# Reordering VectorE's, GpSimd's and ScalarE's queues at five places of a two-layer block, with fewer filler matmuls

## The chip, the cores and the metric

One core of a Trainium2 chip runs the whole program. The metric is the device time of one execution in microseconds (us); the kernel before took 265.34 us, the median of three runs (264.55 to 266.07).

The engines are TensorE (PE in the profile, its weight loads PEld), VectorE (DVE), ScalarE (ACT), GpSimd (POOL) and SyncE (SP), which only issues DMAs here. Each works through a queue of its own in order. They meet through semaphores alone: an instruction or a wait that isn't yet allowed to go on holds all that stands behind it in the same queue.

## The reference, cut to what matters

x is (4, 256, 256), float32. Two layers follow one another; the second begins with a conditioning path.

```python
# layer 0
scale, shift = split(cond @ W_emb + b_emb)
xn = rms_norm(x, g_norm) * (1 + scale) + shift
q, k, v = heads(xn @ W_qkv)                      # 16 heads of 16
o = softmax(rms_norm(q) @ rms_norm(k).T / 4) @ v
y = o + o @ W_out
qy = round(y / sx)                               # sx = max|y| / 127, w1 and w2 quantised by channel
h = gelu(qy @ q(w1).T * (sx * s1) + b1)
qh = round(h / sh)                               # sh = max|h| / 127
x = x + (qh @ q(w2).T * (sh * s2) + b2)
# layer 1
br = x.reshape(4, 8, 32, 256).sum(2)             # blocks of 32 tokens
keys = rms_norm(br @ Wk.T) * rms_weight
attn = softmax(keys @ query)                     # over the 8 blocks of a batch
x2 = layernorm(x + (attn @ br) @ Wo.T) * ln_gamma + ln_beta
z = x2 @ ternary(W_syn).T + b_syn
hidden = where(z >= (102nd largest of the row), relu(z), 0)
x = x + layernorm(x2 + hidden @ ternary(W_out).T + b_out) * gamma + beta
```

## The kernel before

Everything stays in SBUF: x is eight tiles of 128 tokens by 256 features (T = 8, two to a batch), and each weight is loaded once in the first 30 us. Each engine has one function with its queue written out by hand, and nothing reorders it. The stages follow one another, since the two quantisations need a maximum over everything and the block softmax needs all tokens.

*Start.* ScalarE computes the sum of squares of each x batch (`rms_x(b)`, L637), VectorE scales (L812), TensorE transposes (L1250), ScalarE evacuates with scale and shift (`evac_xT`, L630, which needs VectorE's `mod_ready`), and TensorE projects tile by tile (`project`, L1260). ScalarE's queue is rms_x(0), rms_x(1), evac_xT(0), rms_x(2), rms_x(3), then a loop over tiles whose first turn ends with evac_xT(1).

*Attention.* For 32 units u (a batch and a pair of heads) TensorE makes scores (L1289), ScalarE exponentiates (L666), TensorE weighs v (L1304). Batch b of the result is moved out of PSUM by VectorE (`move_o`, L916, two halves per batch), turned by TensorE (`tokens_first`, L1321, which needs both halves of its batch), normalised by VectorE (`norm_o`, L922), turned back (L1334) and put through the output projection (L1342), which needs `out_weights` (L909, which adds the identity to W_out). In the same queue VectorE prepares the quantised weights: `scales` (L870: a maximum over w1 or w2, then a tensor_scalar and a reciprocal) releases GpSimd's multiplications of w1 (L475) and w2 (L478); `weight_sum` (L880) sums the magnitudes of a ternary weight; `scale_diagonals` (L952) makes two diagonal matrices for a product much later (L1405). TensorE's order is fixed: after unit 9 it does scores(10), then tokens_first(0), then scores(11).

*GELU quantisation.* ScalarE writes eight tiles `hid[:, f]` of 128x1024. VectorE takes their maximum and `sx_inv` (L989). Then each tile is scaled with the rounding constant added (first step) and the constant taken off into float16 `hq` (second step). Both steps are GpSimd's for f = 2 and 6 (`POOL_F`, L503); for f = 1, 3, 5, 7 the first is ScalarE's (`ACT_F`, L731) and the second VectorE's; both are VectorE's for 0 and 4 (L1017), 0 in two halves. TensorE multiplies tile f into all eight outputs for f below F2_LATE = 5 in order of f, then, once all tiles are there, the last three tiles output by output (L1445). VectorE scales each output and adds it to x + b2 with GpSimd's help (L1030, L508), which gives x1.

*Block softmax.* TensorE sums blocks (L1466) and makes the keys (L1478); ScalarE squares them; GpSimd computes `rk` (L512) and then adds beta to all eight x1 tiles (x1b, L513, which is needed only in the last step of the kernel, L581 and L1229). VectorE multiplies the score (L1050), TensorE turns it into a row (L1482), VectorE and ScalarE make `attn` (L1053 to L1059), TensorE broadcasts it (L1486), VectorE makes `att` (L1062 to L1067), TensorE projects it (L1491), VectorE adds it to x1 and takes the statistics (`ln1_stats`, L1070), and GpSimd's `ln1(b)` (L534) makes the reciprocal standard deviation, for batch 0 when two tiles are through.

*Fillers.* `keep_warm(n, bank)` (L1233) puts n matmuls of 128x128x512 in float16 into a bank that nobody reads. 17 of them stand between the key product and the output product of the block softmax (8, 6 and 3).

Of the kernel before, what the change touches and what calls it, by code (L numbers as in the profile page):

```python
# [19 lines left out]
ALU = mybir.AluOpType  # L20
# [4 lines left out]
B, S, D = 4, 256, 256  # L25
T = B * S // P
# [43 lines left out]
def build(nc, x, cols, rows, w_emb, w_qkv, w_out, w1, w2, wk_t, wo_t, wsyn_t, wout_t, out):  # L70
    ctx = ExitStack()
    with ctx:
# [256 lines left out]
        hq_pool = sem("hq_pool")  # L329
# [56 lines left out]
        POOL_F = (2, 6)  # L386
        F2_LATE = 5
        ACT_F = (1, 3, 5, 7)
# [34 lines left out]
        def _(pool):  # L423
# [79 lines left out]
            pool.wait_ge(sx_ready, 2)  # L503
            for f in POOL_F:
                step(pool.tensor_scalar(hid[:, f, :], hid[:, f, :], sx_inv[:, 1:2], ROUND, ALU.mult, ALU.add))  # L505
                pool.tensor_scalar(hq[:, f, :], hid[:, f, :], 1.0, -ROUND, ALU.mult, ALU.add).then_inc(hq_pool, 1)

# [4 lines left out]
            rstd(rk[:, :], kms[:, :], kss[:, :], 1.0 / D, 1e-6).then_inc(keys_rstd, 1)  # L512
            for t in range(T):  # L513
                pool.tensor_tensor(x1b[:, t, :], x1[:, t, :], r("beta"), ALU.add).then_inc(x1b_ready, 1)
# [114 lines left out]
        def _(act):  # L629
# [29 lines left out]
            rms_x(1)  # L659
            act.wait_ge(mod_ready, 1)  # L660
            evac_xT(0)
            for b in range(2, B):
                rms_x(b)
# [137 lines left out]
        def _(dve):  # L801
# [157 lines left out]
            out_weights()  # L959
            scales(w2s, ld_w2, s2, s2i, w2_inv)  # L960
            move_o(0)
            scale_diagonals()
            weight_sum(0, wsyn, ld_syn)
            move_o(1)
            for b in range(B):
# [51 lines left out]
            for f in range(FT):  # L1017
                if f in POOL_F:
                    continue
# [9 lines left out]
            step(dve.tensor_scalar(scale2[:, :], s2row[:, :], sx[:, 1:2], None, ALU.mult))  # L1029
            for t in range(T):  # L1030
                dve.wait_ge(f2_ready, t // TPB + 1)
                dve.tensor_tensor(xr[:, t, :], bank(4 + t // TPB)[:, D * (t % TPB):D * (t % TPB) + D], scale2[:, :],
                                  ALU.mult).then_inc(f2_scaled, 1)
                if t % 2:
                    dve.wait_ge(f2_scaled, t + 1)
                    dve.tensor_tensor(x1[:, t, :], xr[:, t, :], xb2[:, t, :], ALU.add).then_inc(x1_odd, 1)
# [195 lines left out]
        def _(pe):  # L1232
# [204 lines left out]
            of_pool = of_dve = 0  # L1437
# [7 lines left out]
            for f in range(FT):  # L1445
                if f in POOL_F:
                    of_pool += 1
                    pe.wait_ge(hq_pool, of_pool)
                else:
                    of_dve += 1  # L1450
                    pe.wait_ge(hq_dve, of_dve)
# [28 lines left out]
            keep_warm(8, 3)  # L1480
# [3 lines left out]
            keep_warm(6, 3)  # L1484
# [3 lines left out]
            keep_warm(3, 3)  # L1488
# [161 lines left out]
```

## Time and profile before

| | |
|---|---|
| Median of three runs | 265.34 us |
| Lowest, highest | 264.55, 266.07 us |
| Profiled execution, span from first to last instruction | 264.8 us |
| Busy: TensorE | 210.0 us, 79% |
| Busy: VectorE | 184.9 us, 70% |
| Busy: GpSimd | 149.5 us, 56% |
| Busy: ScalarE | 148.2 us, 56% |
| Mean granted TensorE clock | 0.927 of full |

No separate device time stands with the profiled execution, so its span is what the median is held against.

How to read it: the page first gives the busy time of each engine, then the span in 40 slices of 6.6 us. Each digit is the busy share in tenths, and PEclk is the clock that TensorE was granted, 9 being full and 5 half (2.4 and 1.2 GHz).

```profile
PE   6899997844999989786699198889498898478850
...
DVE  2269986997387647798945829873909787739763
ACT  4488779960576841595600001585895978694110
POOL 6027778450000699402422903499698698878885
PEclk9999999995799999999689959999779999889996
```

Then come the chain of work that ended last, followed back from the last instruction, and groups of instructions by line. The trace also answers with a timeline by engine, with busy times by window, and with all instructions of one line; a timeline's row has the start, the duration from there to the end of the last of its instructions, and in brackets the idle time before it and what ended that.

### The profile page before, as it was taken

The page shows a single profiled execution, that of the slowest core. Times are in us where ns is not written, and L with a number is a line of the kernel's source. Part 1 is how long each engine was busy: PE and PEld are TensorE (multiplying, and loading weights), DVE is VectorE, ACT ScalarE, POOL GpSimd, SP SyncE. Part 2 cuts the span into 40 slices and gives each one's busy share as a digit, 9 for nine tenths or more (in the row PEclk, how much of TensorE's full clock was granted, in tenths as well). Part 3 has the DMA queues.
Part 4 walks back from the last instruction along what each step waited for, and adds up shares of the span by engine and source line. Part 5 has one row for each costly group of instructions (what it writes and reads, how often), then busy time and mean ns, then how long its engine had stood idle before and what let it go on. Part 6 is the DMA issues. An engine that isn't in the chain of part 4 may idle for free.

```text
span 264.8 us, 3896 instructions
## 1 busy us (share of the span) xinstructions
PE 210.0 (79%) x1364; PEld 123.8 (47%) x1364; DVE 184.9 (70%) x325; ACT 148.2 (56%) x230; POOL 149.5 (56%) x266
## 2 busy tenths in 40 slices
PE   6899997844999989786699198889498898478850
PEld 2556664313545456222487054444135575366540
DVE  2269986997387647798945829873909787739763
ACT  4488779960576841595600001585895978694110
POOL 6027778450000699402422903499698698878885
PEclk9999999995799999999689959999779999889996
DMA  5999200000000000000000000000000000000101
GB/s 132 392 371 380 80 1 1 2 2 0 0 2 2 0 2 0 0 0 0 2 1 0 0 2 0 0 1 2 0 0 1 1 2 0 20 20 2 42 23 56
DMA packets 6676, 10.25 MB, mean 39 GB/s; under 512 B 640, under 2 KB 5504, under 8 KB 6528
## 3 DMA queue, kind: packets, MB, share of 16 engines
q1 hardware_dynamic: 6656, 9.99, 10.9%
q8 instruction: 11, 0.18, 0.3%
q14 instruction: 9, 0.07, 0.1%
HBM read 8.94 MB, written 1.05 MB: 38 GB/s over the span
## 4 chain that ended last, share of the span: by engine, by line
PE 34%; POOL 27%; DVE 18%; issue 8%; ACT 8%; DMA 3%; SPq 1%; POOLq 0%; ACTq 0%; DVEq 0%
POOL ne L549 7%; PE banks L1267 5%; PE banks L1315 5%; PE banks L1236 3%; PE banks L1441 3%; POOL nt L551 3%; PE banks L1347 3%; POOL rs L430 3%; DMA xs<-in_x 3%; PE banks L1299 3%; PE banks L1271 2%; ACT stacks L726 2%; POOL xb L524 2%; POOL xb L519 2%; POOL late L581 2%
## 5 line engine op out<-in xcount | busy, mean ns | idle before, releaser
L767 ACT ACTIVATE early<-vaug,nt 128x1024 bf16<-128x1024 f32 x40 | 45.7, 1144 | 14.7 <-POOL nt L551 7.9
L1236 PE MATMUL banks<-ident_h 128*128 128x512 f16 x178 | 48.7, 414 | 3.5 <-DVE ident_h L806 2.2
L669 ACT ACTIVATE probs<-banks,nbound 128x1024 f32<-128x1024 f32 x32 | 34.3, 1122 | 17.0 <-PE banks L1299 16.7
L1236 PEld LDWEIGHTS banks<-ident_h 128*128 128x128 f16 x178 | 18.1, 107 | 24.0 <-issue 6.6
L1568 PE MATMUL banks<-wfin,probs 128*128 128x256 f32 x96 | 23.6, 403 | 4.1 <-ACT probs L775 4.1
L1568 PEld LDWEIGHTS banks<-wfin,probs 128*128 128x128 f32 x96 | 18.9, 202 | 7.3 <-issue 3.2
L549 POOL TENSOR_SCALAR ne<-signs,na,nb 128x1 f32<-128x1 f32 x32 | 19.4, 608 | 1.7 <-ACT early L767 1.6
L1315 PE MATMUL banks<-probs,vaug 128*32 128x256 f32 x256 | 18.0, 401 | 0.2 <-ACT probs L669 0.2
L1267 PE MATMUL banks<-wqkv,xnT 128*128 128x512 f32 x32 | 15.4, 603 | 1.3 <-ACT xnT L634 1.3
L1299 PE MATMUL banks<-stacks 64*128 64x256 f16 x128 | 13.2, 285 | 2.6 <-ACT probs L669 1.4
L1125 DVE SCALAR_TENSOR_TENSOR w1s<-vaug,tpos 128x1024 f32<-128x1024 f32 x8 | 10.2, 1280 | 7.0 <-POOL tpos L556 7.0
L1168 DVE SCALAR_TENSOR_TENSOR probs<-vaug,thresh 128x1024 f32<-128x1024 f32 x8 | 10.9, 1404 | 3.8 <-DVE flag L1145 2.6
L1520 PE MATMUL banks<-tsyn,w1q 128*128 128x512 f16 x32 | 13.1, 410 | 0.0
L1520 PE MATMUL banks<-tsyn,w2q 128*128 128x512 f16 x32 | 13.1, 410 | 0.0
L461 POOL TENSOR_TENSOR early<-early,ggt 128x256 f32<-128x256 f32 x8 | 5.8, 729 | 12.1 <-DVE early L864 11.9
L1441 PE MATMUL banks<-w2qT,early 128*128 128x256 f16 x64 | 10.2, 331 | 3.1 <-DVE early L1028 3.1
L482 POOL PARTITION_ALL_REDUCE wtot<-wsum x1 | 0.4, 410 | 21.5 <-DVE wsum L882 21.5
L429 POOL TENSOR_SCALAR ve<-mv 128x1 f32<-128x1 f32 (+1 forms) x12 | 4.1, 340 | 14.1 <-DVE mv L1075 13.4
L1330 PE MATMUL banks<-ident,late 128*128 128x128 f32 x32 | 5.3, 317 | 8.6 <-DVE late L920 8.6
L505 POOL TENSOR_SCALAR stacks<-stacks,sx_inv 128x1024 f32<-128x1024 f32 x2 | 2.7, 1340 | 14.9 <-DVE sx_inv L996 14.9
L841 DVE TENSOR_TENSOR early<-early 128x512 f16<-128x512 f32 x8 | 8.0, 1002 | 4.1 <-ACT early L699 3.9
L1548 PE MATMUL banks<-ident,probs 128*128 128x128 f32 x64 | 8.5, 276 | 3.0 <-DVE probs L1168 1.4
(214 smaller groups left out, 522.0 us busy)
## 6 DMA issues: line engine op xcount, KB each, us to landing
row<-in_rows SPq DMA_DIRECT2D x1, 1536.0 KB, 10.8
xs<-in_x SPq DMA_DIRECT2D x4, 256.0 KB, 7.4
w1s<-in_w SPq DMA_DIRECT2D x1, 1024.0 KB, 12.8
w2s<-in_w SPq DMA_DIRECT2D x1, 1024.0 KB, 9.8
wsyn<-in_wsyn_t SPq DMA_DIRECT2D x1, 1024.0 KB, 11.4
wfin<-in_wout_t SPq DMA_DIRECT2D x1, 1024.0 KB, 13.8
out_x<-late SPq DMA_DIRECT2D x8, 128.0 KB, 1.7
wqkv<-in_w_qkv SPq DMA_DIRECT2D x1, 768.0 KB, 7.0
```

What stands on the lines that cost most here:

```text
L549: step(pool.tensor_scalar(ne[:, t:t + 1], signs[:, t, i:i + 1], na[:, t, i:i + 1], nb[:, t, i:i + 1], ALU.mult, ALU.add))
L669: nc.scalar.activation(probs[:, u % 4, :], pairs[u % 2][:, :], ACT.Exp, bias=nbound[:, 0:1], scale=DH ** -0.5 / QK_SCALE ** 2).then_inc(ex ...
L767: nc.scalar.activation(junk[len(counts) % 2], zp[:, t % 4, :], ACT.Sign, bias=nt[:, t, i:i + 1], accum_out=signs[:, t, i:i + 1]).then_inc( ...
L1125: step(dve.scalar_tensor_tensor(out=below, in0=z, scalar=tpos[:, t:t + 1], in1=z, op0=ALU.is_le, op1=ALU.mult))
L1168: dve.scalar_tensor_tensor(out=hidden[:, t % 2, :], in0=z, scalar=thresh[:, t:t + 1], in1=z, op0=ALU.is_ge, op1=ALU.mult).then_inc(hid_rea ...
L1236: nc.tensor.matmul(bank(bk), ident_h[:, :], ident_h[:, :].unsqueeze(1).broadcast_to([P, 4, P]), start=True, stop=True)
L1267: ins = nc.tensor.matmul(bank(1 + i), xnT[:, k, P * t:P * t + P], wqkv[:, k, 0:2 * D], start=(k == 0), stop=(k == KD - 1))
L1299: ins = nc.tensor.matmul(pairs[u % 2][:, at:at + S], kT[rows_, a, S * b + P * k:S * b + P * k + P], qT[rows_, a, S * b:S * b + S], start=T ...
L1315: ins = nc.tensor.matmul(bank(4 + q % 2)[32 * j:32 * j + 32, S * (g % 2):S * (g % 2) + S], vaug[:, TPB * b + k, 4 * (g % 4) + j, :], probs ...
L1441: return nc.tensor.matmul(bank(4 + t // TPB)[:, D * (t % TPB):D * (t % TPB) + D], hq[:, f, P * t:P * t + P], w2qT[:, f, :], start=(f == 0 ...
L1520: ins = nc.tensor.matmul(pairs[t % 2][:, cols_], part[:, k, P * t:P * t + P], tsyn[:, k, cols_], start=False, stop=(k == KD - 1 and part i ...
L1568: ins = nc.tensor.matmul(bank(6 + t % 2)[:, 0:D], hT[:, t % 2, P * f:P * f + P], tfin[:, f, :], start=(f == 0), stop=(f == FT - 1))
```

## The change

It touches five places.

1. ScalarE's rms_x(1) moves behind evac_xT(0).
2. VectorE's out_weights() and scale_diagonals() move from between the attention moves to behind move_o(1).
3. In the GELU quantisation GpSimd has no tiles; f = 6 gets its first step from ScalarE and its second from VectorE, f = 2 both from VectorE. VectorE's queue then waits for `xb2_ready`, which it got from GpSimd's order before.
4. GpSimd adds beta to x1 (x1b) only after `attn_ready`.
5. The fillers of the block softmax go from 8, 6, 3 to 4, 3, 2.

```diff
--- before.py
+++ after.py
@@ -326,7 +326,6 @@
         yq_ready = sem("yq_ready")
         f1_ready = sem("f1_ready")
         gelu_done = sem("gelu_done")
-        hq_pool = sem("hq_pool")
         h_scaled = sem("h_scaled")
         hq_dve = sem("hq_dve")
         f2_ready = sem("f2_ready")
@@ -383,9 +382,8 @@
         stored = [sem("stored0"), sem("stored1")]
 
         N_CONST = 5
-        POOL_F = (2, 6)
         F2_LATE = 5
-        ACT_F = (1, 3, 5, 7)
+        ACT_F = (1, 3, 5, 6, 7)
         steps = {"pool": 0, "dve": 0}
 
         def chain(eng, which, s, ins):
@@ -500,16 +498,12 @@
                                row[0:B * BLK, ROWS["query"][0]:ROWS["query"][1]], ALU.mult).then_inc(lnbo_ready, 1)
 
 
-            pool.wait_ge(sx_ready, 2)
-            for f in POOL_F:
-                step(pool.tensor_scalar(hid[:, f, :], hid[:, f, :], sx_inv[:, 1:2], ROUND, ALU.mult, ALU.add))
-                pool.tensor_scalar(hq[:, f, :], hid[:, f, :], 1.0, -ROUND, ALU.mult, ALU.add).then_inc(hq_pool, 1)
-
             for t in range(0, T, 2):
                 pool.wait_ge(f2_scaled, t + 1)
                 pool.tensor_tensor(x1[:, t, :], xr[:, t, :], xb2[:, t, :], ALU.add).then_inc(x1_even, 1)
             pool.wait_ge(keys_sq, 1)
             rstd(rk[:, :], kms[:, :], kss[:, :], 1.0 / D, 1e-6).then_inc(keys_rstd, 1)
+            pool.wait_ge(attn_ready, 1)
             for t in range(T):
                 pool.tensor_tensor(x1b[:, t, :], x1[:, t, :], r("beta"), ALU.add).then_inc(x1b_ready, 1)
 
@@ -656,10 +650,9 @@
             act.wait_ge(consts, 2)
             load_table(ACT.Sqrt)
             rms_x(0)
-            rms_x(1)
             act.wait_ge(mod_ready, 1)
             evac_xT(0)
-            for b in range(2, B):
+            for b in range(1, B):
                 rms_x(b)
             def exponentiate(u):
 
@@ -956,12 +949,12 @@
 
             scales(w1s, ld_w1, s1, s1i, w1_inv)
             move_qT(T - 1)
-            out_weights()
             scales(w2s, ld_w2, s2, s2i, w2_inv)
             move_o(0)
-            scale_diagonals()
             weight_sum(0, wsyn, ld_syn)
             move_o(1)
+            out_weights()
+            scale_diagonals()
             for b in range(B):
                 norm_o(TPB * b)
                 norm_o(TPB * b + 1)
@@ -1015,8 +1008,6 @@
             dve.wait_ge(s2row_moved, 1)
             scaled = 0
             for f in range(FT):
-                if f in POOL_F:
-                    continue
                 if f in ACT_F:
                     scaled += 1
                     dve.wait_ge(h_scaled, scaled)
@@ -1027,6 +1018,7 @@
                                                ALU.add))
                     dve.tensor_scalar(hq[:, f, cols_], hid[:, f, cols_], -ROUND, None, ALU.add).then_inc(hq_dve, 1)
             step(dve.tensor_scalar(scale2[:, :], s2row[:, :], sx[:, 1:2], None, ALU.mult))
+            dve.wait_ge(xb2_ready, T)
             for t in range(T):
                 dve.wait_ge(f2_ready, t // TPB + 1)
                 dve.tensor_tensor(xr[:, t, :], bank(4 + t // TPB)[:, D * (t % TPB):D * (t % TPB) + D], scale2[:, :],
@@ -1434,7 +1426,7 @@
             spread_max(1)
             keep_warm(6, 1)
             pe.wait_ge(s2row_moved, 1)
-            of_pool = of_dve = 0
+            of_dve = 0
 
             def ffn2(f, t):
 
@@ -1443,12 +1435,8 @@
                                         start=(f == 0 and t % TPB == 0), stop=(f == FT - 1), skip_group_check=True)
 
             for f in range(FT):
-                if f in POOL_F:
-                    of_pool += 1
-                    pe.wait_ge(hq_pool, of_pool)
-                else:
-                    of_dve += 1
-                    pe.wait_ge(hq_dve, of_dve)
+                of_dve += 1
+                pe.wait_ge(hq_dve, of_dve)
                 if f < F2_LATE:
                     for t in range(T):
                         if f == 0 and t == T // 2:
@@ -1477,15 +1465,15 @@
             for k in range(KD):
                 ins = nc.tensor.matmul(bank(1)[0:B * BLK, 0:D], brT[:, k, :], wk[:, k, :], start=(k == 0), stop=(k == KD - 1))
             ins.then_inc(keys_ready, 1)
-            keep_warm(8, 3)
+            keep_warm(4, 3)
             pe.wait_ge(score_ready, 1)
             nc.tensor.matmul(bank(2)[0:1, 0:B * BLK], score[:, :], ident[0:B * BLK, 0:B * BLK], start=True,
                              stop=True).then_inc(score_row, 1)
-            keep_warm(6, 3)
+            keep_warm(3, 3)
             pe.wait_ge(attn_ready, 1)
             nc.tensor.matmul(bank(2)[:, 64:64 + B * BLK], ones[0:1, :], attn[:, :, :].rearrange("p b n -> p (b n)"),
                              start=True, stop=True).then_inc(attn_all, 1)
-            keep_warm(3, 3)
+            keep_warm(2, 3)
             pe.wait_ge(att_ready, 1)
             pe.wait_ge(ld_wo, 16)
             for b in range(B):
```

## Rows read from the trace of the kernel before

**Rows 1.** The page: chain that ended last, shares of the span by engine.

```profile
PE 34%; POOL 27%; DVE 18%; issue 8%; ACT 8%; DMA 3%; SPq 1%; POOLq 0%; ACTq 0%; DVEq 0%
```

**Rows 2.** Timeline (start, duration, engine, line, count, [idle before <-releaser]), start.

```profile
9.73 1.67 PE L1236 MATMUL banks<-ident_h 128*128 128x512 f16 x7
...
12.70 1.96 PE L1267 MATMUL banks<-wqkv,xnT 128*128 128x512 f32 x4 [1.30 <-ACT xnT L634]
...
18.37 1.88 PE L1267 MATMUL banks<-wqkv,xnT 128*128 128x512 f32 x4
...
16.50 1.00 ACT L634 ACTIVATE xnT<-banks,mod_b,mod_a 128x256 f32<-128x256 f32 x2
```

**Rows 3.** Timeline of TensorE: tokens_first of three batches.

```profile
63.02 1.97 PE L1330 MATMUL banks<-ident,late 128*128 128x128 f32 x8 [6.80 <-DVE late L920]
...
77.03 1.09 PE L1330 MATMUL banks<-ident,late 128*128 128x128 f32 x8 [0.48 <-DVE late L920]
...
88.24 1.09 PE L1330 MATMUL banks<-ident,late 128*128 128x128 f32 x8 [0.49 <-DVE late L920]
```

**Rows 4.** Timeline of VectorE and GpSimd, 46 to 63 us.

```profile
49.50 0.64 DVE L834 COPY stacks<-banks 128x1024 f16<-128x1024 f16 x1
...
50.05 3.56 DVE L913 TENSOR_TENSOR wout<-wout,ident 128x128 f32<-128x128 f32 x2
...
53.54 2.27 DVE L872 TENSOR_REDUCE s<-w2s 128x2 f32<-128x2048 f32 x1
...
56.72 3.45 DVE L954 TENSOR_SCALAR early<-ident,s 128x128 f32<-128x128 f32 x2
...
62.29 0.68 DVE L920 COPY late<-banks 128x512 f32<-128x512 f32 x1
...
49.66 3.60 POOL L475 TENSOR_TENSOR w1s<-w1s,s1i 128x2048 f32<-128x2048 f32 x1 [3.87 <-DVE s1i L874]
```

**Rows 5.** Timeline of VectorE, ScalarE and TensorE, 123 to 137 us.

```profile
123.82 0.49 DVE L1026 TENSOR_SCALAR stacks<-stacks,sx_inv 128x512 f32<-128x512 f32 x1
...
129.97 0.74 DVE L1026 TENSOR_SCALAR stacks<-stacks,sx_inv 128x1024 f32<-128x1024 f32 x1
...
130.75 1.90 DVE L1028 TENSOR_SCALAR early<-stacks 128x1024 f16<-128x1024 f32 x3
...
136.19 0.76 DVE L1032 TENSOR_TENSOR xr<-banks,ggt 128x256 f32<-128x256 f32 x2 [3.29 <-PE banks L1441]
...
123.82 4.63 ACT L732 ACTIVATE stacks<-stacks,round_col,sx_inv 128x1024 f32<-128x1024 f32 x4 [2.98 <-DVE sx_inv L996]
...
129.51 8.54 PE L1441 MATMUL banks<-w2qT,early 128*128 128x256 f16 x56 [0.41 <-DVE early L1028]
```

**Rows 6.** Timeline of GpSimd and VectorE, 146 to 161 us.

```profile
146.43 5.47 POOL L514 TENSOR_TENSOR wsyn<-xs,row 128x256 f32<-128x256 f32 x8
...
160.66 0.19 POOL L429 TENSOR_SCALAR ve<-mv 128x2 f32<-128x2 f32 x1 [8.75 <-DVE mv L1075]
...
146.54 5.37 DVE L1050 TENSOR_TENSOR score<-raw,rk 32x1 f32<-32x1 f32 x1 [1.13 <-POOL rk L430]
...
153.36 0.18 DVE L1059 TENSOR_TENSOR attn<-sexp,srec 1x32 f32<-1x32 f32 x1
...
155.50 0.29 DVE L1063 TENSOR_TENSOR prod<-brT,banks 128x32 f32<-128x32 f32 x2 [1.96 <-PE banks L1486]
```

**Rows 7.** One line's instructions, L853: duration in ns min/median/max.

```profile
L853 DVE TENSOR_REDUCE ssq<-early x8: 674/683/686, 15.6 to 40.3; 128x32 f32<-128x512 f32 x8
```

**Rows 8.** Windows A:B: length, busy us (instructions) of each engine, PEclk, DMA, GB/s.

```profile
28.00:42.00 14.00, 13.46 (x101) 9.00 (x99) 11.81 (x20) 11.05 (x22) 9.99 (x13) 1.00 0.01 4
...
63.00:69.00 6.00, 5.98 (x38) 3.23 (x40) 2.50 (x5) 2.13 (x2) 0.00 (x0) 0.50 0.00 0
...
128.00:134.00 6.00, 5.52 (x26) 3.61 (x27) 4.88 (x8) 1.94 (x3) 0.91 (x1) 0.50 0.00 0
...
176.00:256.00 80.00, 65.59 (x333) 42.09 (x332) 56.48 (x100) 54.01 (x91) 67.61 (x137) 0.94 0.03 9
```

## The prediction, made before the changed kernel was run

> **What bounds the kernel now.** I read the chain that ended last first [rows 1]: it is spread over TensorE (34%), GpSimd (27%), VectorE (18%) and ScalarE (8%). No engine bounds the whole; the kernel is a string of stages, and each has to be read by itself. So I followed the chain in order of time and looked for pieces in which one engine works while the other three wait, and then for what that engine was doing. Four places touched by the change show this.
>
> First, the start: TensorE's first projection at 12.70 waits for ScalarE, which evacuates the first transposed x only after it has squared the second x batch [rows 2]. Second, between 56 and 63 us TensorE is idle for 6.80 us and released by VectorE's copy of the first attention batch [rows 3]; VectorE is full all that time, and two of its jobs there, L913 and L954, last 3.56 and 3.45 us for two 128x128 instructions each [rows 4]. Third, from 123.8 us TensorE waits piece by piece for quantised GELU tiles, and VectorE's next job (the scaling of the second FFN product) starts at 136.19 [rows 5]. Fourth, VectorE's product of 32 scores takes 5.37 us, exactly beside GpSimd's eight x1b additions, 5.47 us [rows 6].
>
> These two groups [rows 4, 6] show one mechanism: a VectorE instruction whose operands all lie in SBUF and which either reads two of them or is a float32 tensor_scalar stands until GpSimd's run ends (GpSimd's multiplication ends at 49.66 + 3.60 = 53.26, the two L913 instructions at 53.61). A copy out of PSUM beside the same multiplication took its ordinary time (0.64 us, against 0.68 us with GpSimd idle), and the eight reductions of L853 all took 674 to 686 ns, although GpSimd is busy 9.99 of the 14 us in which half of them lie [rows 4, 7, 8].
>
> **Part A, the start (rms_x(1) behind evac_xT(0)).** TensorE's seven fillers end at 9.73 + 1.67 = 11.40 us, so its first projection could start up to 1.30 us earlier [rows 2]. But ScalarE still owes three rms_x groups before the t loop, and so it reaches the next evacuation at 16.50, ending 17.50, as before. TensorE can't start the projection of tile 2 before that; now it starts at 18.37 [rows 2], so at about 17.6 instead of 18.37: 0.7 us. VectorE's and ScalarE's norm work of tile 1 runs beside it and can eat part. I take 0.6, bounds 0 and 1.3. The moved group issues no DMA.
>
> **Part B, the first attention batch (out_weights and scale_diagonals behind move_o(1)).** VectorE's queue after the change: the copy of qT ends at 50.1; the reduction of w2s takes 2.3 us (to 52.4), unharmed by GpSimd if what the eight short ones show holds for it; the small tensor_scalar of L873 is of the kind that stands, until 53.3; the reciprocal follows, 53.6; move_o(0), 0.6 us, to 54.2; the reduction of wsyn, 2.27 us (same shape as that of w2s), to 56.4; move_o(1), 0.68 us, ready at 57.1. It is ready at 62.97 now [rows 4]: 5.9 us. If L873 is too small to be held, 0.4 more, since move_o(1) needs the products before TensorE's idle time, which began at 56.22. If the long reductions are held by GpSimd after all, move_o(1) waits for the w2s multiplication (53.7 to 57.3) and 2.3 us of reduction: 59.6 to 60.2, so only 2.9 us. I take 5.9.
>
> What lies behind the moved work: the two out_weights and two diagonal instructions, about 0.28 us each (the rest of their time was the stand), now lie between move_o(1) and norm_o(0): 1.1 us, while TensorE transposes the same tile; norm_o(0) can start some 0.7 us after the transposes begin, so about 0.4 us late, covered by the time to the next transposes, which TensorE reaches only after a product. Their own users (the output projection, the diagonal product at 105 us) come later. Cost nothing; without that cover 0.4.
>
> Then the clock. TensorE's granted clock in 63 to 69 us is 0.50, 1.2 instead of 2.4 GHz, after 6.8 us of idleness [rows 8], and the first eight transposes take 1.97 us against 1.09 in the next batch. From tokens_first(0) to tokens_first(1) are 14.01 us, from there to the next 11.21 [rows 3]. With an idle time of under 1 us the clock should stay at 2.4 GHz, and the first batch take what the second takes: 2.8 us. Bounds 0 and 2.8. Part B: 5.9 + 2.8 = 8.7.
>
> A rule of the Trainium skill bears on the reductions. In the rows, those of 512 elements were not slowed. VectorE: DVE Perf Modes, section on the perf-mode tier table, says that tensor_reduce has only the one-element mode, and GPSIMD Engine Reference, section Key points, puts contention only to two-port modes and two SBUF inputs. By that rule Part B is worth its 8.7; no row here shows a long reduction beside a long GpSimd run, and without the rule the bound of 2.9 stays for the first term.
>
> **Part C, GELU quantisation (GpSimd's two tiles to VectorE and ScalarE).** I count VectorE's queue from 123.82. Free of GpSimd, scaling of 1024 elements takes 0.78 us from start to start (129.97 to 130.75) and the second step 0.61; a half tile 0.52 and 0.33, from the first instruction's 0.49 and the same rates [rows 5]. Two halves: 1.7 us, 125.5. f=1: 0.6, 126.1. f=2: 1.4, 127.5. f=3: 0.6, 128.1. f=4: 1.4, 129.5. f=5, 6, 7: 1.8, 131.4. ScalarE's five tiles at 4.63 / 4 = 1.16 us end at 129.6 and are never late. So the last tile comes at 131.4; now it comes at 130.75 + 1.90 = 132.65 [rows 5]: only 1.3 us. The larger part is TensorE: now it gets 8 of its 64 products before 129.51, and runs at clock 0.50 in 128 to 134 [rows 5, 8]. With tiles arriving about every 0.9 us it has the first 40 products done by 130.5, needs 6 more after 131.4 (0.11 us each at full clock: 56 took 8.54 us, of which the first 4.5 ran at half; 8.54 - 4.5 / 2 = 6.3 full us / 56) and VectorE starts its scaling at 132.3 instead of 136.19: 3.9 us. If the clock falls as now, the 46 products take 0.22 each, from 126.2 on with short waits: 134.4, so 1.8 us. The two tiles removed from GpSimd cost it nothing; the additional wait for xb2 asks for something that was ready some 30 us before.
>
> **Part D, block softmax (x1b behind attn_ready, eight fillers fewer).** L1050 takes about 0.18 us, as L1059 of the same size does, instead of 5.37: 5.2 us [rows 6]. Behind it the six fillers at half clock held the next product: attn was ready at 153.54 and its broadcast reached VectorE at 155.50 [rows 6]; with three at full clock the wait shrinks to 0.7: 1.3 us. Behind it two fillers at full clock instead of three at half (0.24 each at full clock, by the first row of the start: 1.67 / 7; so 0.5 instead of 1.4, in part under VectorE's sum): 0.6, an estimate. So the output product would come 7.1 us earlier and, since its first four matmuls would run at full instead of half clock, the first statistics some 0.6 more, 7.7 (an estimate). But now x1b stands in GpSimd's queue ahead of ln1(0): from attn_ready (153.54 - 5.2 = 148.4) 5.5 us to 153.9, whereas the statistics would want GpSimd at 160.66 - 7.7 = 153.0. GpSimd becomes the end of this stage: 160.66 - 153.95 = 6.7 us. VectorE's work beside x1b reads PSUM or reduces, the kinds that went on undisturbed [rows 4, 7]; bn_stats isn't shown beside GpSimd. Bounds 5.0 (bn_stats held until 153.9, then one and a half tiles) and 7.2.
>
> **The sum** against the profiled span: 0.6 + 8.7 + 3.9 + 6.7 = 19.9; 264.8 - 19.9 = 244.9. The median of the three runs is 265.34, 0.5 above the span; so 245.4. The stages don't overlap, and what follows 172 us is only shifted.
>
> **The rivals.** (1) The clock falls anyway: TensorE still pauses between pieces in C and D, and D has 8 of 17 fillers less. For it speaks that it is at half from 128 to 134 now, though 8 products lie before 129.51 [rows 5, 8]; against it that TensorE would be busy 4.4 (40 x 0.11) of 6.6 us in C. It would cost 2.1 in C: 247.5. The Trainium skill, TensorE: Matmul & The Clock Gate, Part 1, says the same way that the half clock is the default and activity releases it; D's fewer fillers speak against the change by that rule, and by it the time would be that 247.5. (2) GpSimd holds the long reductions: 3.0 less in B, and with a longer idle time perhaps the 2.8 too: 248.4 to 251.2. (3) bn_stats is held by x1b: 1.7 less: 247.1. (4) The change doesn't bring what it says in A and in B's clock, because ScalarE's exponentials, which lose their head start, or its queue set the pace: 0.6 + 2.8 less: 248.8. (5) Slower than before: with fewer fillers TensorE enters the last stretch at 1.2 GHz and doesn't get out of it. TensorE is busy 65.6 of 80 us from 176 to 256 at clock 0.94 [rows 8]; each such us at half clock costs up to one, so beyond 20 us of it, about a third, the change loses; at half of it, 33 us, the time would be 245.4 + 33 = 278. Against it: fillers stand all along that stretch, and the change leaves them.
>
> **How the numbers follow.** The sum as it stands, 0.55 (own range 243.5 to 247); rival 1, 0.17; 2, 0.08; 3, 0.08; 4, 0.09; 5, 0.03. The low end is the sum plus A's and L873's bounds (1.1) and 1 us of run to run: 243.3. The high end takes in 1, 3, 4 and the first half of 2: 250.0. About 0.5% is what a measurement of this kernel can tell from no change; faster by more 0.95, within 0.02, slower 0.03.
>
> **What would show it.** In the new profile: TensorE's idle time ahead of the first tokens_first under 1.2 us and clock 1.00 in the 6 us behind it; L913 and L954 at under 0.6 us each; the two reductions still 2.27; the scaling of the second product 8.5 us behind sx_inv instead of 12.4; L1050 under 0.3; and ahead of ln1(0) GpSimd busy with x1b, not idle. What would make it wrong: an idle gap of the same size under another name right behind one that went, above all in front of move_o(1) or ln1(0).

## The result and the profile after

The changed kernel takes 247.22 us (median of four runs, 247.02 to 247.31), the kernel before 265.7 us (264.55 to 268.25). The ratio is 0.930, 95% interval 0.925 to 0.934: 18.5 us or 7.0% less. The forecast was 245.4 us, range 243.3 to 250.0.

The profiled execution of the changed kernel has a span of 245.5 us; the forecast for that span was 244.9. That same execution took 247.31 us as a whole, so 1.8 us lie around the span, and not the 0.5 that the prediction had taken from a profile and a median that belong to different executions. With 1.8 us around its span of 264.8, the profiled execution of the kernel before would be one of 266.6 us, 0.9 above its median (an estimate).

The head of the new page, with the busy times and the slices of TensorE's clock:

```profile
span 245.5 us, 3880 instructions
PE 200.2 (82%) x1356; PEld 118.4 (48%) x1356; DVE 174.3 (71%) x328; ACT 149.2 (61%) x231; POOL 144.2 (59%) x262
...
PEclk9999999999999999999999999998699999799996
```

The slices of TensorE's clock below 9 that stood in the first two thirds of the span are gone; those of the last stage stayed. These are the lines that answer to [rows 2], start, of the changed kernel (timeline, TensorE and ScalarE):

```profile
10.62 1.98 PE L1259 MATMUL banks<-wqkv,xnT 128*128 128x512 f32 x4 [0.34 <-DMA wqkv<-in_w_qkv]
...
17.81 1.96 PE L1259 MATMUL banks<-wqkv,xnT 128*128 128x512 f32 x4 [1.12 <-ACT xnT L628]
...
9.16 1.02 ACT L628 ACTIVATE xnT<-banks,mod_b,mod_a 128x256 f32<-128x256 f32 x2 [4.06 <-DVE mod_b L814]
11.31 0.42 ACT L634 ACTIVATE early<-xs 128x256 f32<-128x256 f32 x1 [1.13 <-DMA xs<-in_x]
...
16.50 1.00 ACT L628 ACTIVATE xnT<-banks,mod_b,mod_a 128x256 f32<-128x256 f32 x2
```

The evacuation ran from 9.16, and the first projection starts 2.1 us earlier than in [rows 2], released by the landing of its weights. Only about half of that is the change's: VectorE had the scale and shift ready at 9.12 here and at 10.25 in the trace of before, because TensorE's first twelve fillers took 4.44 us instead of 5.30. A second trace of the changed kernel, with 10.37 and 5.30, has the first projection at 11.57, 1.1 us earlier than in [rows 2]. The projection of tile 2 gains only 0.56 in both: it waits for the second evacuation, which still stands at 16.50. That is what was foreseen. What was not: the second x batch landed at 11.31 here and at 10.41 in the trace of before (see the experiments).

To [rows 3, 4] answer these (TensorE, then VectorE, then GpSimd):

```profile
56.71 1.09 PE L1322 MATMUL banks<-ident,late 128*128 128x128 f32 x8 [0.69 <-DVE late L913]
...
67.92 1.09 PE L1322 MATMUL banks<-ident,late 128*128 128x128 f32 x8 [0.49 <-DVE late L913]
...
46.66 2.27 DVE L865 TENSOR_REDUCE s<-w1s 128x8 f32<-128x2048 f32 x1
...
49.84 2.28 DVE L865 TENSOR_REDUCE s<-w2s 128x2 f32<-128x2048 f32 x1
52.15 0.92 DVE L866 TENSOR_SCALAR s<-s 128x2 f32<-128x2 f32 x1
...
53.19 0.67 DVE L913 COPY late<-banks 128x512 f32<-128x512 f32 x1
53.78 2.28 DVE L875 TENSOR_REDUCE wsum<-wsyn 128x1 f32<-128x2048 f32 x1
55.97 0.68 DVE L913 COPY late<-banks 128x512 f32<-128x512 f32 x1
56.57 0.73 DVE L906 TENSOR_TENSOR wout<-wout,ident 128x128 f32<-128x128 f32 x2
57.22 0.47 DVE L947 TENSOR_SCALAR early<-ident,s 128x128 f32<-128x128 f32 x2
...
49.45 3.60 POOL L473 TENSOR_TENSOR w1s<-w1s,s1i 128x2048 f32<-128x2048 f32 x1 [3.87 <-DVE s1i L867]
53.35 3.60 POOL L476 TENSOR_TENSOR w2s<-w2s,s2i 128x2048 f32<-128x2048 f32 x1 [0.30 <-DVE s2i L867]
```

TensorE's idle time is 0.69 instead of 6.80 us, its eight transposes take 1.09 instead of 1.97, and from the first tokens_first to the second are 11.21 instead of 14.01 us. VectorE's rows show each part of the mechanism: two reductions of 2.28 us ran undisturbed inside GpSimd's multiplications; so did a copy out of PSUM (the one at 55.97); the tiny tensor_scalar of 128x2 elements, 0.17 us elsewhere, stood for 0.92, until GpSimd's first multiplication ended at 53.05.

To [rows 5] and [rows 6] answer:

```profile
115.17 0.49 DVE L1017 TENSOR_SCALAR stacks<-stacks,sx_inv 128x512 f32<-128x512 f32 x1
...
120.27 2.50 DVE L1019 TENSOR_SCALAR early<-stacks 128x1024 f16<-128x1024 f32 x4
...
123.86 0.83 DVE L1024 TENSOR_TENSOR xr<-banks,ggt 128x256 f32<-128x256 f32 x2 [0.83 <-PE banks L1433]
...
134.18 0.15 DVE L1042 TENSOR_TENSOR score<-raw,rk 32x1 f32<-32x1 f32 x1 [1.13 <-POOL rk L428]
...
135.99 5.50 POOL L508 TENSOR_TENSOR wsyn<-xs,row 128x256 f32<-128x256 f32 x8 [1.91 <-DVE attn L1051]
141.58 0.19 POOL L427 TENSOR_SCALAR ve<-mv 128x2 f32<-128x2 f32 x1
```

The last tile comes 7.60 us behind the start of the first step (8.83 before), the scaling 8.69 us (12.37 before). The score takes 0.15 us instead of 5.37. ln1(0) follows x1b without an idle bracket: GpSimd is the end of this stage.

### The profile page after: what moved, and what is told of

Read it like the earlier page. It is cut to its first block, busy times and chain, and to the rows that moved or that the text cites. A ratio compares the mean times of both kernels' runs of the same rounds, so it can differ in the third digit from the quotient of the medians.

```text
span 245.5 us, 3880 instructions
## 1 busy us (share of the span) xinstructions
PE 200.2 (82%) x1356; PEld 118.4 (48%) x1356; DVE 174.3 (71%) x328; ACT 149.2 (61%) x231; POOL 144.2 (59%) x262
## 2 busy tenths in 40 slices
DMA packets 6676, 10.25 MB, mean 42 GB/s; under 512 B 640, under 2 KB 5504, under 8 KB 6528
## 3 DMA queue, kind: packets, MB, share of 16 engines
HBM read 8.94 MB, written 1.05 MB: 41 GB/s over the span
## 4 chain that ended last, share of the span: by engine, by line
POOL 31%; PE 27%; DVE 17%; issue 10%; ACT 10%; DMA 3%; SPq 1%; POOLq 0%; ACTq 0%; DVEq 0%
POOL ne L543 7%; PE banks L1307 5%; POOL nt L545 3%; DMA xs<-in_x 3%; PE banks L1339 3%; POOL rs L428 3%; PE banks L1259 3%; PE banks L1291 3%; ACT stacks L719 2%; POOL xb L518 2%; POOL xb L513 2%; POOL late L575 2%; POOL late L569 2%; DVE early L1019 2%; POOL wsyn L508 2%
## 5 line engine op out<-in xcount | busy, mean ns | idle before, releaser
L1228 PE MATMUL banks<-ident_h 128*128 128x512 f16 x170 | 44.1, 396 | 3.4 <-DVE ident_h L799 2.2
L1228 PEld LDWEIGHTS banks<-ident_h 128*128 128x128 f16 x170 | 16.9, 105 | 21.7 <-issue 4.6
L503 POOL TENSOR_TENSOR xs<-xr,xb 128x256 f32<-128x256 f32 x4 | 2.9, 725 | 26.1 <-DVE xr L1024 26.1
L1307 PE MATMUL banks<-probs,vaug 128*32 128x256 f32 x256 | 17.1, 385 | 0.2 <-ACT probs L662 0.2
L1291 PE MATMUL banks<-stacks 64*128 64x256 f16 x128 | 12.6, 274 | 2.4 <-ACT probs L662 1.4
L719 ACT ACTIVATE stacks<-banks,col,sc 128x1024 f32<-128x1024 f32 x8 | 9.2, 1200 | 3.3 <-PE banks L1421 3.2
L834 DVE TENSOR_TENSOR early<-early 128x512 f16<-128x512 f32 x8 | 8.7, 1082 | 3.5 <-ACT early L692 3.4
L484 POOL TENSOR_TENSOR xb<-xs,row 128x256 f32<-128x256 f32 x8 | 6.5, 847 | 7.2 <-issue 7.2
L467 POOL TENSOR_TENSOR early<-early 128x512 f16<-128x512 f32 x8 | 10.2, 1276 | 0.7
L545 POOL TENSOR_TENSOR nt<-nt,ne 128x1 f32<-128x1 f32 x32 | 9.0, 281 | 2.7
```

Of the source, the lines that this page charges most:

```text
L545: ins = pool.tensor_tensor(nt[:, t, i + 1:i + 2], nt[:, t, i:i + 1], ne[:, t:t + 1], ALU.add)
L719: nc.scalar.activation(hid[:, f, :], pairs[f % 2][:, :], ACT.Gelu, bias=col[:, COLS["b1"][0] + f:COLS["b1"][0] + f + 1], scale=sc1[:, f:f ...
L1228: nc.tensor.matmul(bank(bk), ident_h[:, :], ident_h[:, :].unsqueeze(1).broadcast_to([P, 4, P]), start=True, stop=True)
L1291: ins = nc.tensor.matmul(pairs[u % 2][:, at:at + S], kT[rows_, a, S * b + P * k:S * b + P * k + P], qT[rows_, a, S * b:S * b + S], start=T ...
L1307: ins = nc.tensor.matmul(bank(4 + q % 2)[32 * j:32 * j + 32, S * (g % 2):S * (g % 2) + S], vaug[:, TPB * b + k, 4 * (g % 4) + j, :], probs ...
```

## Experiments

Times between two events of the same trace are used wherever possible, because the kernel before moves by 4 us from execution to execution (263.98 to 268.41 in 31 of them), and its median moves too: on one and the same chip it was 267.97 us beside A to D alone (seven executions) and 265.99 us later (those 31). The changed kernel hardly moves.

**One part at a time.** Each part was made alone on the kernel before; the diffs are those parts of the diff that stands ahead of the prediction. Part A alone (rms_x(1) behind evac_xT(0)):

> The kernel before with the start's reordering alone (rms_x(1) behind evac_xT(0)). Theory, parts are separate stages and ScalarE's queue gives the first microsecond back: TensorE's first projection starts some 1 to 2 us earlier, but the projection of tile 2 only about 0.6 us earlier and VectorE's reduction over w1 at 46.7 instead of 46.9 us; the whole time falls by 0.2 us or nothing measurable. Rival, the start stays ahead: the whole time falls by 1.3 us.

Part B alone (out_weights and scale_diagonals moved):

> The kernel before with out_weights and scale_diagonals behind move_o(1) alone. Theory: 8.7 to 8.9 us less, 6.1 of it ahead of the first tokens_first and 2.8 in the batch behind it, whose clock is 1.00 instead of 0.50. Up to 0.5 us of it may be lost ahead of the first FFN product, if GpSimd's bias preparation ends later against the other engines. Rival, the parts work only together: under 7 us.

Part C alone (GELU tiles of GpSimd to ScalarE and VectorE):

> The kernel before with the GELU quantisation's change alone. Theory: 3.7 us less; the last hq tile comes 7.6 us behind sx_inv instead of 8.8, and the clock stays at 1.00 in those 8 us, so that VectorE's first scaling starts 8.7 us behind sx_inv instead of 12.4. Rival, the clock owes that to the earlier parts: 1.3 to 1.8 us less.

Part D alone (x1b behind attn_ready, fillers 4, 3, 2):

> The kernel before with x1b behind attn_ready and 8 fillers fewer. Theory: 6.7 us less, L1050 at 0.15 us, and ln1(0) released by GpSimd's own x1b and not by VectorE's statistics. Rival, the stage depends on the clock that the other parts keep: under 6 us.

| kernel | median us | ratio to before, 95% | the part's own stretch | that stretch in the trace of before |
|---|---|---|---|---|
| A alone | 264.49 | 0.987 (0.980 to 0.995) | start to the reduction over w1 46.48 | 46.87 |
| B alone | 258.91 | 0.966 (0.958 to 0.975) | reduction over w1 to tokens_first(1) 21.26 | 30.16 |
| C alone | 262.57 | 0.980 (0.973 to 0.988) | sx_inv to scaling 8.89 | 12.57 |
| D alone | 261.24 | 0.974 (0.966 to 0.982) | score to ln1(0) 7.39 | 14.12 |

B, C and D gain in their own stretch alone what they gain there together: 8.90, 3.68 and 6.73 us, against 8.9, 3.7 and 6.7 between the two first traces. So they don't need each other. The ratios can't confirm it: the four gains add up to 9.2%, against 7.0% for the whole change, with intervals of 1.6 points each and a median of before that may have stood 2 us too high. Part D is two changes at once: the score's 5.2 us are the moved x1b, and how the other 1.5 us divide between the smaller number of fillers and the rest was not tested.

But B, C and D alone all had a bad start: their traces have the reduction over w1 at 50.46, 50.29 and 50.90 us, against 46.87 in the trace of before and 46.48 with A alone. And A alone gained 1.3%, not 0.1% (1.5 us, or 0.6%, against the later median of before). In its trace the first projection starts at 12.09, only 0.6 us earlier and not 1 to 2, because the seven fillers ahead of it took 2.86 us instead of 1.67. The expectation for A had missed something.

**What part A is worth.** The changed kernel with the start put back:

```diff
             rms_x(0)
+            rms_x(1)
             act.wait_ge(mod_ready, 1)
             evac_xT(0)
-            for b in range(1, B):
+            for b in range(2, B):
```

> The changed kernel with the start's reordering taken back. Theory, late x: in executions in which the second x batch lands a microsecond later than in the trace of before, ScalarE holds the evacuation, TensorE idles over 3 us, its clock falls to 0.50 and the first projection takes 3.75 us: 247.5 to 251.5 us, with a spread of over 1 us between runs, and a median 2 to 4 us above that of the changed kernel. Rival, the trace of before is typical: 0.2 us above the changed kernel, spread as there.

and the changed kernel again beside it:

> The changed kernel again, beside the next three on the same chip. Expected 247.2 us, its runs within 0.3 us of one another, since its first projection doesn't wait for the second x batch.

The changed kernel took 247.14 us (246.87 to 247.36, six runs), the one without A 249.72 (248.81 to 251.61): 2.6 us, with six times the spread (2.8 us against 0.5, where 0.3 had been expected of the changed kernel). TensorE and ScalarE in the trace of the one without A:

```profile
8.74 1.67 PE L1229 MATMUL banks<-ident_h 128*128 128x512 f16 x7
13.34 3.75 PE L1260 MATMUL banks<-wqkv,xnT 128*128 128x512 f32 x4 [2.93 <-ACT xnT L628]
...
22.06 1.88 PE L1260 MATMUL banks<-wqkv,xnT 128*128 128x512 f32 x4
...
11.05 0.42 ACT L634 ACTIVATE early<-xs 128x256 f32<-128x256 f32 x1 [5.74 <-DMA xs<-in_x]
```

and the window of 14 to 20 us (columns as in [rows 8]):

```profile
14.00:20.00 6.00, 6.00 (x14) 3.42 (x13) 2.75 (x9) 2.90 (x10) 0.00 (x0) 0.54 1.05 365
```

The second batch landed at 11.05 instead of 10.41. TensorE idled 2.93 us, and the first projection then took 3.75 us instead of 1.96, with the granted clock near half (0.54 over the window). Tile 2 was projected at 22.06 instead of 18.37. A lateness of 0.6 us had become 3.7.

The landing is only one half of this. In the trace of GpSimd held back (below), which has the old start too, the batch landed at 10.97, nearly as late:

```profile
13.26 1.96 PE L1268 MATMUL banks<-wqkv,xnT 128*128 128x512 f32 x4 [1.89 <-ACT xnT L635]
...
18.93 1.88 PE L1268 MATMUL banks<-wqkv,xnT 128*128 128x512 f32 x4
```

There TensorE's seven fillers ended at 11.37, not at 10.41 as without A. It idled 1.89 us instead of 2.93, the projection kept its 1.96 us, and tile 2 came 0.56 us later than in the trace of before: the lateness and no more. So the dear case needs a late batch and a TensorE that is through its fillers early; when it is through varies from execution to execution as well. Over all traces, the reduction over w1 stands between 46.87 and 51.12 us in the eight with the old start and the loads in their old order, and between 46.17 and 47.01 in the five with the new one.

To see the landing as a cause, the kernel before with the x batches loaded in the order 0, 2, 3, 1:

```diff
-            for b in range(B):
+            for b in (0, 2, 3, 1):
                 sp.dma_start(xs[:, TPB * b:TPB * b + TPB, :],
```

> The kernel before with the second x batch loaded last of the four. Theory: it lands over 12 us, the first projection starts at 13.5 us or later at clock 0.50 and takes 3.75 instead of 1.96 us, tile 2's projection comes at 22 us or later and not at 18.4, in every run: 268 to 270 us, and less spread than the kernel before. Rival, a late batch costs only its own lateness: 1 to 2 us.

It took 268.58 us (266.50 to 269.58), ratio 1.009 (1.005 to 1.013). The batch came at 12.60, by ScalarE's timeline, and the first projection at 14.88, by TensorE's:

```profile
14.88 3.75 PE L1267 MATMUL banks<-wqkv,xnT 128*128 128x512 f32 x4 [4.07 <-ACT xnT L634]
...
23.25 1.88 PE L1267 MATMUL banks<-wqkv,xnT 128*128 128x512 f32 x4
```

The numbers of the start are as expected, and they put the rival out: against the trace of before the batch is 2.19 us later, and the reduction over w1 4.48 us (51.35). The whole time can't do that alone: it is 2.6 us longer, with an interval of 1.2 to 3.4. And not every run lay in 268 to 270 us, nor is the spread small (3.1 us), so other stages vary too. The next experiment shows one of them.

**The clock behind the idle time.** The kernel before with fillers in the hole:

```diff
                     if d == 2:
+                        if b == 0:
+                            keep_warm(30, 7)
                         tokens_first(b)
```

> The kernel before, VectorE's order untouched, with 30 fillers (6.5 us at full clock) ahead of the first tokens_first, where TensorE idles for 6.8 us. Theory, the clock is a price of its own: tokens_first(0) still 15.4 to 16.2 us behind the reduction over w1 (VectorE sets it), the clock 1.00 in the 6 us behind it and the batch 11.2 instead of 14.0 us, 2.8 us less in all. Rival, the batch behind is long because VectorE's or ScalarE's work piles up: 14.0 us stay.

The rows of TensorE in its timeline, at the first two calls of tokens_first:

```profile
65.15 1.09 PE L1330 MATMUL banks<-ident,late 128*128 128x128 f32 x8 [0.21 <-DVE late L920]
...
76.36 1.09 PE L1330 MATMUL banks<-ident,late 128*128 128x128 f32 x8 [0.49 <-DVE late L920]
```

tokens_first(0) came 16.14 us behind the reduction over w1 (16.15 before), and the batch behind it took 11.21 us. The granted clock from 65 to 71 us was 1.00. So the half clock and nothing else made this batch long, as the prediction's 2.8 us had it. But the whole kernel gained only 1.2 us (264.79, ratio 0.996, 0.993 to 1.000). The other traces with the old order show a part of the reason: their first batch took 13.51, 13.00, 12.88, 13.05 and 12.76 us (A, C, D alone, late x, and more fillers in the quantisation, below), and only the trace of before 14.01, all of them behind 6.8 us of idle time. The price of the half clock was 1.6 to 2.3 us there; the trace of before had the dearest case. The interval of the ratio reaches to 2.0 us.

**The meeting, not the place in the queue.** The kernel before with VectorE's order untouched, and GpSimd's two multiplications held back:

```diff
+            pool.wait_ge(o_moved, 2)
             pool.wait_ge(w1_inv, 1)
```

> The kernel before, VectorE's order untouched, but GpSimd holds its multiplications of w1 and w2 until both halves of the first attention batch are moved. Theory, the price is the meeting of two engines and not the place in the queue: L913 and L954 take under 0.7 us each instead of 3.56 and 3.45, and the second move_o starts some 9.5 to 10 us behind the start of the reduction over w1 instead of 15.42; part of this is given back where the quantisation of w1 waits for GpSimd. Rival, these instructions are slow by themselves: 15.4 us stay.

VectorE's and GpSimd's rows:

```profile
50.59 0.48 DVE L914 TENSOR_TENSOR wout<-wout,ident 128x128 f32<-128x128 f32 x2
...
54.18 0.47 DVE L955 TENSOR_SCALAR early<-ident,s 128x128 f32<-128x128 f32 x2
...
56.76 0.68 DVE L921 COPY late<-banks 128x512 f32<-128x512 f32 x1
...
61.16 4.61 DVE L879 TENSOR_SCALAR w1q<-w1s 128x2048 f16<-128x2048 f32 x1 [1.63 <-POOL w1s L476]
...
57.52 3.60 POOL L476 TENSOR_TENSOR w1s<-w1s,s1i 128x2048 f32<-128x2048 f32 x1 [11.19 <-DVE late L921]
61.09 3.60 POOL L479 TENSOR_TENSOR w2s<-w2s,s2i 128x2048 f32<-128x2048 f32 x1
```

The two pairs took 0.48 and 0.47 us in their old place, and the second move_o started 9.35 us behind the reduction instead of 15.42. So the meeting was the price. Most of the gain went again at the next meeting: the quantisation of w1 waited 1.63 us for GpSimd's result, lost the race against the second multiplication, and stood 4.61 us; the first batch took 16.59 us. From the reduction over w1 to tokens_first(1) are 26.68 us, against 28.91 to 30.16 in the six traces in which VectorE's and GpSimd's order here is the old one and no fillers stand in the hole, and 21.26 in the changed kernel. In all 264.73 us, ratio 0.996 (0.993 to 1.000). The change under study is better because it moves VectorE's work behind the copy that TensorE waits for, to where GpSimd is nearly done, and not GpSimd's to where VectorE needs it.

**Tiles or clock in part C.** The kernel before with 15 more fillers between the pieces of the second product:

```diff
-            keep_warm(6, 1)
+            keep_warm(10, 1)
             pe.wait_ge(s2row_moved, 1)
...
                         if f == 0 and t == T // 2:
+                            keep_warm(8, 1)
                             of_dve += 1
...
                         ffn2(f, t)
+                    if f == 0:
+                        keep_warm(3, 1)
```

> The kernel before with 15 more fillers between the pieces of the GELU quantisation's product, GpSimd's tiles left. Theory: the last tile still comes 8.8 us behind sx_inv, but the clock stays at 1.00, and VectorE's first scaling starts 9.9 us behind sx_inv instead of 12.4: about 2.5 us of part C's 3.7 are the clock, 1.2 the tiles. Rival, the tiles are all of it: 12.4 stays.

VectorE's scaling, and the window of 131 to 137 us:

```profile
136.92 0.76 DVE L1032 TENSOR_TENSOR xr<-banks,ggt 128x256 f32<-128x256 f32 x2 [1.03 <-PE banks L1441]
```

```profile
131.00:137.00 6.00, 5.79 (x50) 4.65 (x50) 4.93 (x8) 1.94 (x3) 0.89 (x1) 1.00 0.00 0
```

The clock stayed at 1.00, the last tile came 8.8 us behind, as expected, and the scaling started 10.31 us behind sx_inv (10.11 behind the first step, where 9.9 had been expected). The traces of A, B and D alone, late x, fillers in the hole and GpSimd held back, all with the old quantisation, have 11.71 to 11.98, and only the trace of before 12.57. Of part C's gain, 1.4 us (10.31 to 8.89) are the tiles, and 1.4 to 2.3 the clock. This trace is of the longest of the ten executions, 265.83 us; its reduction over w1 stood at 51.12, so it had the dear start, ahead of this stretch. The kernel took 263.98 us, ratio 0.991 (0.987 to 0.995): 2.0 us, where 2.5 were expected from the dearest case.

**What the changed kernel leaves.** Two pieces of its trace point to more: GpSimd is the end of the block softmax, though it idles 3.87 us ahead of the key's square; and two VectorE instructions behind the first sx_inv take 1.26 and 1.10 us, beside the last part of GpSimd's bias preparation. Both are meetings in GpSimd's queue. First move, on the changed kernel:

```diff
+            pool.wait_ge(x1_even, T // 2)
+            pool.wait_ge(x1_odd, 2)
+            for t in range(4):
+                pool.tensor_tensor(x1b[:, t, :], x1[:, t, :], r("beta"), ALU.add).then_inc(x1b_ready, 1)
             pool.wait_ge(keys_sq, 1)
...
             pool.wait_ge(attn_ready, 1)
-            for t in range(T):
+            pool.wait_ge(x1_odd, T // 2)
+            for t in range(4, T):
```

> The first of these two moves alone. Theory: 0.95 us less than the changed kernel, 246.3; the additions of the first half run from 129.4 to 132.2 us of its trace, beside copies out of PSUM. Rival, VectorE's two-input product L1037 at 132.6 is held by them: nothing gained.

It took 246.24 us (245.57 to 247.45), 0.9 less than the changed kernel beside it by the medians, though two of its six runs (247.17 and 247.45) lie within that kernel's range or above it. In its trace the score to ln1(0) take 6.22 us instead of 7.40, and the four additions end at 132.28, before VectorE's two-input product at 132.66, which keeps its 0.41 us. The second move added to it:

```diff
             for j in range(3):
+                if j == 2:
+                    pool.wait_ge(gelu_done, 1)
                 step(pool.tensor_scalar(bsyn3[32 * j:32 * j + 32, :], bs[32 * j:32 * j + 32, :], 1.0, 1.0, ALU.mult,
```

> The changed kernel with two more moves in GpSimd's queue: four of the eight x1b additions ahead of the wait for the keys (GpSimd idles there), and the last third of the bias preparation behind the first GELU tile. Theory: ln1(0) is then released by VectorE's statistics, 0.95 us less; the two VectorE instructions behind the first sx_inv take 0.8 and 0.7 instead of 1.26 and 1.10, 0.8 us less; together 1.7 us less than the changed kernel, 245.5. Rival: both only move idle time (the first block product or the scaling waits for GpSimd instead): 247.2 or above.

It took 245.26 us (244.77 to 246.71), 1.9 less than the changed kernel, ratio to the kernel before 0.923 (0.919 to 0.928). The rows (VectorE, then GpSimd):

```profile
97.99 0.75 DVE L1001 TENSOR_SCALAR xnT<-xnT,sx_inv 128x1024 f32<-128x1024 f32 x1
98.78 0.69 DVE L1002 TENSOR_SCALAR wqkv<-xnT 128x1024 f16<-128x1024 f32 x1
...
128.02 2.83 POOL L509 TENSOR_TENSOR wsyn<-xs,row 128x256 f32<-128x256 f32 x4
...
134.58 2.77 POOL L515 TENSOR_TENSOR wsyn<-xs,row 128x256 f32<-128x256 f32 x4 [1.91 <-DVE attn L1058]
139.00 0.19 POOL L427 TENSOR_SCALAR ve<-mv 128x2 f32<-128x2 f32 x1 [1.65 <-DVE mv L1074]
```

The instructions took 0.75 and 0.69 us, and GpSimd idled 1.65 us ahead of ln1(0), which VectorE's statistics now release. All six runs of this version are faster than all six of the changed kernel beside it.

## Why the prediction was right, and where it was off

*What bounds the kernel.* Right: the stages are separate, and B, C and D each took from their own stretch alone what they took there together.

*Part A.* The working was right for the execution that it looked at: 0.56 us at tile 2, and 0.2 at the reduction over w1 (46.87 to 46.66), where 0.6 stood. The step that failed is its bound of 1.3 us. It treated the landing of the second x batch as fixed, and so the sum missed that the old order can turn a late landing, behind fillers that end early, into idleness and half clock. Measured over runs the part is worth 2.6 us.

*Part B.* First term 5.9, measured 6.1 (15.42 to 9.31 us from the reduction to the second move_o). The queue came out as worked: reductions at 2.28, L873's instruction held, move_o(1) 9.31 us behind the reduction against a forecast 9.5. The pairs of out_weights and scale_diagonals took 0.73 and 0.47 us behind it (the first a little over the 0.6 that was named, since GpSimd's multiplication of w2 ran until 56.95), and cost TensorE nothing: its batch takes the same 11.21 us as the next. The 0.73 us are outside the sign that asked for under 0.6. Second term, the clock, 2.8: right against the trace of before, 1.6 to 2.3 against others. Rival 2 (long reductions held) is refuted by the two rows of 2.28 us, rival 4 by the batch of 11.21.

*A term that wasn't in the sum.* From sx_inv to the first FFN product the changed kernel takes 3.47 us and not 3.04: the scaling behind sx_inv met the end of GpSimd's bias preparation and took 1.26 us instead of 0.81. That preparation follows an all-reduce behind which GpSimd was silent for 7.16 us here and 6.69 in the trace of before. It isn't the change's doing: in the nine traces built on the kernel before the same stretch takes 3.02 to 3.66 us, and 3.24 in the second trace of the changed kernel. The run that moves the preparation away has 2.57. The sum took the stretches between its four parts as unchanged, and that leaves out that a queue with a delay of its own meets the others elsewhere each time.

*Part C.* 3.9 forecast, 3.7 measured. The last tile came at 7.60 us, as worked (131.4 - 123.8 = 7.6); the clock stayed at 1.00. Rival 1, the fallen clock, didn't occur, neither here nor in the block softmax with its nine fillers (1.00 from 134 to 141 us). Its price has a slip in the count: 46 products at 0.22 us from 126.2 on would end at 136.3. The 134.4 that it names fit the 38 products that are left when tile 0's eight are done. No run here shows the changed order at a fallen clock.

*Part D.* 6.7 forecast, 6.7 measured, with GpSimd's x1b at its end as foreseen. The row of 0.15 us shows the 5.2 us; the 1.3 and 0.6 us behind it, put down to fillers and clock, no run shows by themselves. bn_stats beside it took its ordinary 0.43 us, so rival 3 is out.

*The sum.* 19.9 forecast, 19.3 between the two spans. What was off in the time is mostly the other step: 0.5 us around the span instead of 1.8, which makes 1.3 of the 1.8 us between 245.4 and 247.22. That the rest is small is in part luck. Two sizes read from one trace were off in opposite directions and nearly cancelled: the price of the clock, too high by about 1.6 us over B and C against the mean of the other traces, and part A, too low by 2.

*Slower.* Rival 5 didn't occur: from 150 to 240 us the changed kernel's clock is 0.94, as it was from 176 to 256 us in [rows 8].

## What to carry over

Look for short VectorE instructions that take microseconds, and hold their times against GpSimd's: moving either to where the other is idle costs no instruction, and a reduction or an operand in PSUM can stay. Price an idle TensorE twice, once for the wait and once for the half clock behind it; and take that price from several executions, for it depends on more than the length of the wait. A wait for a load that stands in a queue ahead of other work is worth what a late landing makes of it, and that depends on what the other engines do meanwhile, not only on what one trace shows.

## What was not expected of the hardware

A VectorE instruction held by GpSimd can wait for a whole run and not for one instruction: L1050 stood through eight of GpSimd's x1b additions (5.37 of 5.47 us), and in the held-back kernel the quantisation lost to the second of two multiplications, 4.61 us. The Trainium skill, SBUF — State Buffer, section SBUF: two separate sides, says of the shared pair that whoever "starts first gets the pair for the whole instruction"; the traces agree for single ones, and show beside it that in these two places GpSimd's next instruction comes ahead of the waiting one. It isn't so everywhere. Behind the first sx_inv of the changed kernel the two took turns:

```profile
98.46 0.72 POOL L495 TENSOR_TENSOR row<-row 128x256 f32<-128x256 f32 x1
99.26 1.05 POOL L497 TENSOR_TENSOR row<-row 32x256 f32<-32x256 f32 x1
...
98.47 1.26 DVE L994 TENSOR_SCALAR xnT<-xnT,sx_inv 128x1024 f32<-128x1024 f32 x1
99.77 1.10 DVE L995 TENSOR_SCALAR wqkv<-xnT 128x1024 f16<-128x1024 f32 x1
```

VectorE's first stood for GpSimd's first only, and then GpSimd's second took 1.05 us instead of the 0.72 that it takes alone. Here 0.08 us lie between the end of one GpSimd instruction and the start of the next; in the two other places the next starts before the last has ended (61.09 against 61.12 us for the multiplications). That this gap decides it fits all three places; no run has tested it.

Being small is no protection: 128x2 elements stood 0.92 us, 32x1 elements 5.37.

The span and the time of the same execution differ by about 1.8 us in every run here (1.75 to 1.91) (247.31 and 245.5 for the changed kernel, 268.87 and 267.1 for the one with the late batch).
